# Session scores on one core: two of five row parts get a second buffer, the attention dots become one accumulating operation per row, and the order of the parts and of two small products changes

## The chip, the cores and the metric

The kernel runs on one core of a Trainium2 chip. The metric is the device time of one execution in microseconds, from the start to the end of the program as the runtime measures it; the median of three runs stands for a kernel. The core has five engines with queues of their own: PE (TensorE, matrix products), DVE (VectorE), ACT (ScalarE), POOL (GpSimd) and SP (SyncE, which here issues transfers). They meet through semaphores.

## The reference, cut to what matters

A table of 37,501 items with 128 numbers each is smoothed twice over a graph of 450,000 edges. Then 1,024 sessions of 50 items are summed up by an attention, and each session is scored against the whole table.

```python
g = _global_item_conv(item_emb, rows, cols, adj_values, LAYERS)   # two rounds of segment_sum
hidden = g[items]
seq_hidden = jnp.take_along_axis(hidden, alias_inputs[:, :, None], axis=1)
sess = seq_hidden.sum(axis=1)
q = sess @ Wq.T + bq
k = seq_hidden @ Wk.T + bk
v = seq_hidden @ Wv.T + bv
att = jnp.einsum('bd,bld->bl', q, k) / jnp.sqrt(jnp.asarray(DIM, jnp.float32))
w = jax.nn.softmax(att, axis=-1)
sess_emb = jnp.einsum('bl,bld->bd', w, v)
select = W_K * _normalize(sess_emb)
g_norm = _normalize(g)
scores = select @ g_norm.T
```

All of it is in fp32; the output has 1,024 rows of 37,501 scores, 153.6 MB.

## The kernel before, in words

The program has three stages: the edges are sorted (to about 2,000 us), the two rounds of the graph sum run (to about 10,740 us), and the table is normalised and turned, and the sessions are scored (the rest, some 830 us). The change touches the last stage alone.

There the 1,024 sessions are taken as 8 groups of 128, one session to a partition. A group's 50 rows are kept as 5 **parts** of 10 rows each (`seq_part(parity, x)`, 128 partitions x 10 x 128 numbers). Part 0, the head, has two buffers, one for even and one for odd groups; parts 1 to 4, the body, have one each. For a group the engines do this:

- POOL gathers each of the 50 rows with one indirect transfer (line 582), in the order of the parts. A wait ahead of each part keeps it from writing into a buffer that is still read: parts 1 to 4 of a group wait until the same part (and the one ahead of it) of the previous group has been mixed, the head until the group two before is done with.
- DVE adds the rows up (`add_part`: lines 1454 and 1456 for the parts, 1458 and 1460 to put them together), spread between its copies of scores.
- PE turns the sum (`turn_sum`, line 705), makes the query (`make_q`, line 709), and the query times the key matrix, called qk (`make_qk`, line 714). DVE copies the turned sum between the first two (line 1465), ACT adds the bias between the last two (`bias_q`, line 949).
- DVE (`attend`) multiplies each part by qk (line 1469, into a buffer `prod`) and sums the products of each row (line 1471); that gives the 50 attention values `att`. Some small operations and an exponential of ACT (`exponentials`, line 953) follow, then each part is multiplied by its weights and folded in half (lines 1481 and 1484).
- PE mixes the weighted rows, part by part (`mix`, line 721, 10 recorded matmuls for a part), and the rest (lines 727 to 732) makes the vector `select_t` against which the table is scored.

The scoring of one group is a **pass**: 12 turns over three slots of 1,024 columns and a tail of 637, that is 37 chunks; a full chunk is four recorded matmuls of line 739. Each chunk goes from PSUM by a copy (slots 0 and 2 on ACT, line 969; slot 1 on DVE, line 1499) into one of three staging buffers, and from there to memory by a transfer that SP issues.

The attention of group g + 1 is worked between the chunks of the pass of group g, at places written out by hand. On PE: `turn_sum`, `make_q` and `make_qk` after the slots 0, 1 and 2 of turn `MEET` = 6, the mixing after the slots of turn `MIX_TURN` = 10, two parts at a time, the rest in turn 11. On DVE: the parts are added after its copies of turns 0, 1, 2, 4 and 5 (`SUM_AFTER`), and all of `attend` follows then. ACT waits for the attention values ahead of its copies of turn `EXP_TURN` = 9. Each engine works its queue in the order written, so a wait there holds back all that stands behind it.

Of the kernel before, what the change touches and what calls it, by code (L numbers as in the profile page):

```python
# [9 lines left out]
ALU = mybir.AluOpType  # L10
ACT = mybir.ActivationFunctionType
AX = mybir.AxisListType

P = 128
# [79 lines left out]
PART = 10  # L94
PARTS = LENGTH // PART
SCORE_COLS = 1024
SCORE_SLOTS = 3
# [83 lines left out]
def bass_graph_session_scores(  # L181
# [13 lines left out]
    with ctx:  # L195
# [48 lines left out]
        def by_block(x):  # L244
# [16 lines left out]


        emb_part = side[:, 0:EMB_BLOCKS * DIM].rearrange("p (j d) -> p j d", d=DIM)
        NW = NORM_BLOCKS * DIM
        squares = [side[:, k * NW:(k + 1) * NW].rearrange("p (j d) -> p j d", d=DIM) for k in range(2)]
        normed = [side[:, (2 + k) * NW:(3 + k) * NW].rearrange("p (j d) -> p j d", d=DIM) for k in range(2)]
        row_scale = work[:, (PARTS + 1) * PART * DIM:(PARTS + 1) * PART * DIM + BLOCKS]
        out_stage = [side[:, k * SCORE_COLS:(k + 1) * SCORE_COLS] for k in range(SCORE_SLOTS)]
        sess_sum, part_sum, turned, q_t, select = (
            side[:, TURN_COLS + k * P:TURN_COLS + (k + 1) * P] for k in range(5))  # L270

        def seq_part(parity, x):

            at = (parity if x == 0 else x + 1) * PART * DIM
            return work[:, at:at + PART * DIM].rearrange("p (l d) -> p l d", d=DIM)

# [9 lines left out]

        prod = patterns[:, :].rearrange("p (l d) -> p l d", d=DIM)
        picked_i = room[:, 12288 + PART * DIM:12288 + PART * DIM + S + 2 * LENGTH].bitcast(I32)
# [32 lines left out]

        spare = (PARTS + 1) * PART * DIM + BLOCKS
        assert spare + P <= 8192
        select_t = [side[:, small:small + P], work[:, spare:spare + P]]
        att, prob = side[:, small + 128:small + 178], side[:, small + 178:small + 228]
        qk = side[:, small + 228:small + 229 + DIM]
        tiny = sb("tiny", [P, 8], F32)
# [78 lines left out]
        head_in = [sem(f"head_in{k}") for k in range(2)]  # L406
        body_in = [sem(f"body_in{k}") for k in range(PARTS - 1)]
        att_step = sem("att_step")
        sess_summed = sem("sess_summed")
        sess_turned = sem("sess_turned")  # L410
# [125 lines left out]
        def _(pool):  # L536
# [33 lines left out]
            def _(i):  # L570
                for parity in range(2):
                    g = i * 2 + parity
                    groups = held(pool, g + 1)
                    mixed = [held(pool, g * PARTS - PARTS + (x + 1 if x else 0)) for x in range(PARTS)]
                    for x in range(PARTS):
                        pool.wait_ge(g_written, 16 * (len(PIECES) + 1))
                        pool.wait_ge(indices_ready, groups)


                        wait_past(pool, seq_mixed, mixed[x])  # L580
                        for l in range(PART):
                            pool.indirect_dma_start(  # L582
                                seq_part(parity, x)[:, l, :], None, g_table,
                                bass.IndirectOffsetOnAxis(group_items[parity][:, x * PART + l:x * PART + l + 1], 0),
                            ).then_inc(body_in[x - 1] if x else head_in[parity], 16)


        @block.tensor
        def _(pe):
# [126 lines left out]
            def mix(g, parity, parts):  # L716

                for x in parts:
                    pe.wait_ge(seq_weighted, g * PARTS + x + 1)
                    for l in range(PART // 2):  # L720
                        last = pe.matmul(mix_ps, seq_part(parity, x)[:, l, :], ident[:, :], start=(x == 0 and l == 0),  # L721
                                         stop=(x == PARTS - 1 and l == PART // 2 - 1))
                    last.then_inc(seq_mixed, 1)
# [22 lines left out]
            def scores_of(g, parity, more):  # L746
# [8 lines left out]
                if more:  # L755
                    turn_sum(g + 1)
                slot(1, g, parity, MEET)
                if more:
                    make_q(g + 1)
                slot(2, g, parity, MEET)  # L760
                if more:
                    make_qk(g + 1)
                with pe.Fori(MEET + 1, MIX_TURN) as i:
# [237 lines left out]
        def _(dve):  # L1001
# [431 lines left out]

            ATT_STEPS = 3 * PARTS + 2 * (PARTS - 1) + 7

# [10 lines left out]
            def add_part(g, parity, x, step):  # L1446

                if x == 0:
                    dve.wait_ge(head_in[parity], (g - parity) * (8 * PART) + 16 * PART)
                else:  # L1450
                    dve.wait_ge(body_in[x - 1], g * (16 * PART) + 16 * PART)
                rows_of = seq_part(parity, x).rearrange("p l d -> p d l")
# [9 lines left out]
            def attend(g, parity, step, n):  # L1462
# [4 lines left out]
                step(dve.tensor_copy(qk, qk_ps))  # L1467
                for x in range(PARTS):
                    step(dve.tensor_tensor(prod, seq_part(parity, x), qk[:, None, 0:DIM].to_broadcast([P, PART, DIM]),  # L1469
                                           ALU.mult))  # L1470
                    step(dve.tensor_reduce(att[:, x * PART:(x + 1) * PART], prod, AX.X, ALU.add))  # L1471
                step(dve.tensor_scalar(att, att, mean, qk[:, DIM:DIM + 1], ALU.mult, ALU.add))
# [4 lines left out]
                step(dve.tensor_scalar(prob, prob, tiny[:, 5:6], None, ALU.mult))  # L1477
                for x in range(PARTS):

# [78 lines left out]
```

## Time and profile before

| | us |
|---|---|
| median of 3 runs | 11567.76 |
| lowest and highest run | 11565.37, 11589.62 |
| the profiled execution, its own time | 11573.55 |
| its span, from first to last instruction | 11571.8 |
| busy: PE, DVE, ACT, POOL | 6398.9, 7844.8, 1291.1, 7677.8 |

The profile is of one execution; its span is 1.75 us shorter than its own time, and its time is 5.8 us over the median. A timeline row of the section below starts with the start of an instruction (or of a run of like ones) in us from the span's start and its duration in us; then come engine, line, operation, what it writes and reads, a count, and in brackets how long the engine stood idle before it and what ended that idle time. An f32 matmul stands in the trace as two records.

### The profile page before, as it was taken

Reading aid. Unit: us, or ns where it says so; the run is one execution under the profiler, and the core shown is the slowest. Engines: PE = TensorE matmul, PEld = TensorE weight load, DVE = VectorE, ACT = ScalarE, POOL = GpSimd, SP = SyncE. Lnnn points to the kernel's source line nnn. Section 1 sums busy time; section 2 is a strip of 40 time slices with the busy share of each in tenths; the row PEclk is TensorE's granted clock in tenths of the full one; section 3 lists DMA queues with packets and bytes.
Section 4 is the critical chain, followed back from the end, with each engine's and each line's share of the span. In section 5 each row is a group of like instructions: output and inputs, shape, how many; then the busy total and the mean of one; then the engine's idle time right before and its main releaser. Section 6 shows DMA issues by size and latency. Waiting matters only on the chain.

```text
span 11571.8 us, 127488 instructions
## 1 busy us (share of the span) xinstructions
PE 6398.9 (55%) x33706; PEld 5636.8 (49%) x33706; DVE 7844.8 (68%) x18035; ACT 1291.1 (11%) x1188; POOL 7677.8 (66%) x8024
## 2 busy tenths in 40 slices
PE   3011555556555555555555555555555555555588
PEld 3011555555555555555545555555555555555344
DVE  9999999898997555555555555555555555555754
ACT  2433222222220000000000000000000000000434
POOL 0001777777777777777777777777777777777553
PEclk9855777777777777777777777777777777777799
DMA  0000222222222222222222222222222222322376
GB/s 20 0 0 20 54 54 54 53 54 53 53 54 63 62 62 62 61 61 62 62 62 58 58 58 58 59 58 58 58 58 59 58 58 58 95 71 54 121 261 253
DMA packets 801874, 763.19 MB, mean 66 GB/s; under 512 B 520979, under 2 KB 634260, under 8 KB 801430
## 3 DMA queue, kind: packets, MB, share of 16 engines
q0 software_dynamic: 256512, 525.85, 18.0%
q1 hardware_dynamic: 468050, 190.76, 5.8%
q10 hardware_dynamic: 77124, 44.34, 1.3%
q8 instruction: 86, 1.41, 0.1%
q14 instruction: 102, 0.84, 0.0%
HBM read 562.34 MB, written 198.00 MB: 66 GB/s over the span
## 4 chain that ended last, share of the span: by engine, by line
POOL 42%; issue 21%; PE 15%; DMA 11%; DVE 10%; ACT 0%; POOLq 0%; DVEq 0%; ACTq 0%; SPq 0%
POOL room L559 40%; PE banks L660 12%; DMA room<-h_table,edges 6%; DMA room<-in_emb,edges 5%; POOL room L582 2%; DVE table L1172 2%; DVE table L1169 2%; DVE table L1203 1%; DVE table L1206 1%; PE banks L739 1%; DVE table L1191 1%; DVE room L1469 1%; DVE room L1471 1%; PE banks L602 0%; DVE table L1315 0%
## 5 line engine op out<-in xcount | busy, mean ns | idle before, releaser
L660 PE MATMUL banks<-room 128*128 128x128 f32 x30464 | 5514.8, 355 | 4137.4 <-DMA room<-h_table,edges 2040.2
L660 PEld LDWEIGHTS banks<-room 128*128 128x128 f32 x30464 | 5085.2, 261 | 4566.7 <-DMA room<-in_emb,edges 1990.3
L1315 DVE TENSOR_TENSOR table<-table,banks 128x256 f32 x7616 | 3131.5, 411 | 3318.5 <-PE banks L660 3285.9
L559 POOL DMA_INDIRECT room<-in_emb,edges x3808 | 3659.3, 961 | 2264.4 <-DMA tile_place<-tile_places 1104.5
L559 POOL DMA_INDIRECT room<-h_table,edges x3808 | 3620.5, 951 | 1177.3 <-issue 1037.7
L1290 DVE TENSOR_SCALAR room<-row_f,edges 128x256 f32<-128x256 f32 x7616 | 3157.5, 415 | 13.2 <-DMA h_table<-table 9.9
L582 POOL DMA_INDIRECT room<-g_table,room x400 | 396.8, 992 | 333.2 <-PE banks L721 195.3
L932 ACT ACTIVATE room<-table 128x896 f32 (+1 forms) x42 | 39.8, 949 | 4804.9 <-DVE table L1315 4796.4
L739 PE MATMUL banks<-table,room 128*128 (+1 forms) x1184 | 540.4, 611 | 23.6 <-ACT room L969 22.6
L623 PE MATMUL banks<-ident,table 128*128 128x128 f32 x208 | 48.8, 424 | 779.4 <-DVE table L1175 771.5
L623 PEld LDWEIGHTS banks<-ident,table 128*128 128x128 f32 x208 | 40.9, 223 | 785.6 <-issue 454.2
L806 ACT COPY room<-room 128x2048 f32<-128x2048 f32 x164 | 311.4, 1898 | 603.5 <-DVE room L1206 530.9
L739 PEld LDWEIGHTS banks<-table,room 128*128 128x128 f32 x1184 | 226.3, 197 | 292.1 <-issue 263.5
L806 ACT COPY table<-table 128x2048 f32<-128x2048 f32 x151 | 286.7, 1899 | 651.1 <-DVE table L1206 482.2
L838 ACT COPY banks<-room 128x1024 f32<-128x1024 f32 x164 | 169.9, 1036 | 1057.4 <-DVE room L1175 1053.7
L969 ACT COPY room<-banks 128x1024 f32<-128x1024 f32 (+1 forms) x248 | 246.9, 1001 | 305.9 <-PE banks L739 156.0
L915 ACT COPY room<-room 128x50 int32<-128x50 int32 (+1 forms) x10 | 2.1, 219 | 2325.8 <-DVE room L1383 2325.8
L1169 DVE TENSOR_TENSOR table<-table 128x1024 int32<-128x1024 f32 (+2 forms) x204 | 203.4, 1008 | 9.6 <-ACT table L821 6.8
L1172 DVE TENSOR_TENSOR table<-table 128x1024 f32<-128x1024 f32 (+2 forms) x204 | 203.8, 1010 | 0.0
L1175 DVE TENSOR_TENSOR table<-table 128x1024 f32<-128x1024 f32 (+2 forms) x204 | 203.8, 1010 | 0.0
L1175 DVE TENSOR_TENSOR room<-room,banks 128x1024 f32<-128x1024 f32 (+1 forms) x185 | 200.0, 1090 | 0.0
L1172 DVE TENSOR_TENSOR room<-room,banks 128x1024 f32<-128x1024 f32 (+1 forms) x185 | 200.0, 1090 | 0.0
(190 smaller groups left out, 2662.6 us busy)
## 6 DMA issues: line engine op xcount, KB each, us to landing
out_scores<-room SPq DMA_DIRECT2D x288, 512.0 KB, 3.1
room<-in_emb,edges POOLq DMA_INDIRECT x3808
room<-h_table,edges POOLq DMA_INDIRECT x3808
room<-in_emb SPq DMA_DIRECT2D x98, 192.0 KB, 2.6
edges<-sorted_edges SPq DMA_DIRECT2D x952, 12.0 KB
tile_place<-tile_places SPq DMA_DIRECT2D x952, 0.0 KB
h_table<-table ACTq DMA_DIRECT2D x4, 2432.0 KB, 10.5
g_table<-table ACTq DMA_DIRECT2D x4, 2432.0 KB, 11.6
```

The source lines that it names most:

```text
L559: pool.indirect_dma_start(rows[:, q % 4 * QUARTER + t, :], None, source, bass.IndirectOffsetOnAxis(edges[q // 2][:, at:at + 1], 0),).then_ ...
L582: pool.indirect_dma_start(seq_part(parity, x)[:, l, :], None, g_table, bass.IndirectOffsetOnAxis(group_items[parity][:, x * PART + l:x * P ...
L660: last = pe.matmul(product_ps(q, t)[:, h * DIM:(h + 1) * DIM], places[:, (q % 2) * QUARTER + t, h * P:(h + 1) * P], rows[:, q % 4 * QUARTE ...
L739: last = pe.matmul(banks[:, 2 * k + h, 0:w], select_t[parity], table[:, bass.ds(col + 512 * h, w)], start=True, stop=True)
L806: act.copy(vals[z][(s + 1) % 2], vals[z][s % 2]).then_inc(vals_copied[z], 1)
L838: act.copy(uppers_ps.rearrange("p (b h) -> p b h", h=2 ** bit), uppers).then_inc(uppers_copied, 1)
L969: act.copy(out_stage[k][:, 0:width], pair(k)[:, 0:width]).then_inc(taken[k], 1)
L1169: dve.tensor_tensor(above, a, b, ALU.is_lt if w else ALU.is_gt).then_inc(sort_step[z], 1)
L1172: dve.tensor_tensor(d if w else c, a, b, ALU.min).then_inc(sort_step[z], 1)
L1175: highest = dve.tensor_tensor(c if w else d, a, b, ALU.max)
L1290: return dve.tensor_scalar(places[:, (q % 2) * QUARTER + t, :], row_f, e[:, HALF_TILES + at:HALF_TILES + at + 1], e[:, 2 * HALF_TILES + at ...
L1315: dve.tensor_tensor(into, into, product_ps(q, t), ALU.add).then_inc(folds[y] if t < QUARTER - 1 else folded[y][q % 4], 1)
```

## The change

- `DOUBLED = 2`: parts 0 and 1 have two buffers each, parts 2 to 4 one. The buffers of the last stage move inside the tile `room` to make place (part buffers take 7 x 1,280 numbers where they took 6 x 1,280).
- `WEIGHT_ORDER` = 2, 3, 4, 0, 1: DVE weights the parts with one buffer first, and PE mixes them in that order. POOL's waits follow: a part with one buffer waits for its own mixing in the previous group, which is now the first, second or third; parts 0 and 1 wait for the group two before.
- The dots: 50 operations `scalar_tensor_tensor` with `accum_out`, one per row of 128 numbers, in place of five products and five sums. Each waits until the operation two before it is done, and writes its products into one of two small scratch buffers (`dot`); the buffer `prod` goes.
- On PE `make_q` stands right behind `turn_sum`, and `make_qk` follows after slot 1 of turn 6, where it stood after slot 2.

The core of the diff:

```diff
+DOUBLED = 2
+WEIGHT_ORDER = (*range(DOUBLED, PARTS), *range(DOUBLED))
...
         def seq_part(parity, x):
 
-            at = (parity if x == 0 else x + 1) * PART * DIM
-            return work[:, at:at + PART * DIM].rearrange("p (l d) -> p l d", d=DIM)
+            at = (2 * x + parity if x < DOUBLED else x + DOUBLED) * PART * DIM
+            return room[:, at:at + PART * DIM].rearrange("p (l d) -> p l d", d=DIM)
...
-                    mixed = [held(pool, g * PARTS - PARTS + (x + 1 if x else 0)) for x in range(PARTS)]
+                    mixed = [held(pool, (g - 2 if x < DOUBLED else g - 1) * PARTS + WEIGHT_ORDER.index(x) + 1)
+                             for x in range(PARTS)]
...
-                            ).then_inc(body_in[x - 1] if x else head_in[parity], 16)
+                            ).then_inc((head_in[parity], second_in[parity], *body_in)[x], 16)
...
-                        last = pe.matmul(mix_ps, seq_part(parity, x)[:, l, :], ident[:, :], start=(x == 0 and l == 0),
-                                         stop=(x == PARTS - 1 and l == PART // 2 - 1))
+                        last = pe.matmul(mix_ps, seq_part(parity, WEIGHT_ORDER[x])[:, l, :], ident[:, :],
+                                         start=(x == 0 and l == 0), stop=(x == PARTS - 1 and l == PART // 2 - 1))
...
                 if more:
                     turn_sum(g + 1)
+                if more:
+                    make_q(g + 1)
                 slot(1, g, parity, MEET)
                 if more:
-                    make_q(g + 1)
+                    make_qk(g + 1)
                 slot(2, g, parity, MEET)
-                if more:
-                    make_qk(g + 1)
...
-                for x in range(PARTS):
-                    step(dve.tensor_tensor(prod, seq_part(parity, x), qk[:, None, 0:DIM].to_broadcast([P, PART, DIM]),
-                                           ALU.mult))
-                    step(dve.tensor_reduce(att[:, x * PART:(x + 1) * PART], prod, AX.X, ALU.add))
+                for l in range(LENGTH):
+                    wait_past(dve, dotted, g * LENGTH + l - 1)
+                    dve.scalar_tensor_tensor(
+                        out=dot[l % 2], in0=seq_part(parity, l // PART)[:, l % PART, :], scalar=1.0, in1=qk[:, 0:DIM],
+                        op0=ALU.mult, op1=ALU.mult, accum_out=att[:, l:l + 1]).then_inc(dotted, 1)
+                dve.wait_ge(dotted, g * LENGTH + LENGTH)
...
-                for x in range(PARTS):
+                for x in WEIGHT_ORDER:
```

What stands on two engines, in the first pass (the lines of the changed kernel have other numbers: 746 is the scoring, 712 `turn_sum`, 716 `make_q`, 721 `make_qk`, 1477 the dots).

PE before, in turn 6 of a pass; each chunk is two rows here, `taken` is the copy that frees a slot's PSUM, and lines 705, 709 and 714 are `turn_sum`, `make_q` and `make_qk`:

```order
L739 MATMUL banks<-table,room 128x512 [waits taken0]
L739 MATMUL banks<-table,room 128x512
L705 MATMUL banks<-ident,room 128x128 [waits sess_summed]
L739 MATMUL banks<-table,room 128x512 [waits taken1]
L739 MATMUL banks<-table,room 128x512
L709 MATMUL banks<-room,wq_sb 128x128 [waits sess_placed]
L739 MATMUL banks<-table,room 128x512 [waits taken2]
L739 MATMUL banks<-table,room 128x512
L714 MATMUL banks<-wk_sb,room 128x129 [waits q_biased]
```

PE now, at the same place:

```order
L746 MATMUL banks<-table,room 128x512 [waits taken0]
L746 MATMUL banks<-table,room 128x512
L712 MATMUL banks<-ident,room 128x128 [waits sess_summed]
L716 MATMUL banks<-room,wq_sb 128x128 [waits sess_placed]
L746 MATMUL banks<-table,room 128x512 [waits taken1]
L746 MATMUL banks<-table,room 128x512
L721 MATMUL banks<-wk_sb,room 128x129 [waits q_biased]
L746 MATMUL banks<-table,room 128x512 [waits taken2]
L746 MATMUL banks<-table,room 128x512
```

No chunk stands between `turn_sum` and `make_q` any more, and the chunk of slot 2 now stands behind `make_qk`; the wait for the session's sum (`sess_summed`) is where it was.

DVE before, from the last part's sum to the first product and its row sums (`body_in3` is the landing of the last part, `att_step` counts DVE's own steps); the last two rows come five times:

```order
L1456 TENSOR_REDUCE room<-room 128x128 [waits body_in3]
L1460 TENSOR_TENSOR room<-room 128x128 [waits att_step]
L1465 TENSOR_SCALAR room<-banks 128x128 [waits sess_turned]
L1467 COPY room<-banks 128x129 [waits qk_made]
L1469 TENSOR_TENSOR room<-room 128x1280 [waits att_step]
L1471 TENSOR_REDUCE room<-room 128x10 [waits att_step]
```

DVE now, from the last part's sum to the operation behind the dots:

```order
L1463 TENSOR_REDUCE room<-room 128x128 [waits body_in2]
L1467 TENSOR_TENSOR room<-room 128x128 [waits att_step]
L1472 TENSOR_SCALAR room<-banks 128x128 [waits sess_turned]
L1474 COPY room<-banks 128x129 [waits qk_made]
L1477 SCALAR_TENSOR_TENSOR room<-room 128x128 [waits dotted,att_step]
L1477 SCALAR_TENSOR_TENSOR room<-room 128x128 [waits dotted] x49
L1481 TENSOR_SCALAR room<-room 128x50 [waits dotted]
```

Ten operations have become fifty, each with a wait on one of its own kind; in the groups 3 to 6, which run in a loop, a register operation on DVE's queue stands ahead of each as well.

## Rows read from the trace of the kernel before

**Rows 1.** Timeline of PE: first chunks of the first and of the eighth pass
```profile
10886.69 5.80 PE L739 MATMUL banks<-table,room 128*128 128x512 f32 x8 [0.38 <-DVE room L1492]
...
11504.54 5.82 PE L739 MATMUL banks<-table,room 128*128 128x512 f32 x13 [0.87 <-ACT room L969]
```

**Rows 2.** Timeline of PE, one pass and the next one's turn 6
```profile
11107.39 0.47 PE L705 MATMUL banks<-ident,room 128*128 128x128 f32 x1 [9.38 <-DVE room L1460]
...
11113.87 0.39 PE L714 MATMUL banks<-wk_sb,room 128*128 128x129 f32 x2
11114.09 15.62 PE L739 MATMUL banks<-table,room 128*128 x36
11132.08 2.61 PE L739 MATMUL banks<-table,room 128*128 128x512 f32 x4 [2.37 <-ACT room L969]
11134.48 3.46 PE L721 MATMUL banks<-ident,room 128*128 128x128 f32 x20
...
11152.94 32.92 PE L739 MATMUL banks<-table,room 128*128 128x512 f32 x76 [0.86 <-ACT room L969]
11195.64 0.48 PE L705 MATMUL banks<-ident,room 128*128 128x128 f32 x1 [9.77 <-DVE room L1460]
```

**Rows 3.** Timeline of DVE around that wait
```profile
11107.90 0.29 DVE L1465 TENSOR_SCALAR room<-banks 128x128 f32<-128x128 f32 x1 [0.56 <-PE banks L705]
...
11184.06 1.22 DVE L1499 COPY room<-banks 128x1024 f32<-128x1024 f32 x1 [0.21 <-DMA out_scores<-room]
11192.96 2.30 DVE L1456 TENSOR_REDUCE room<-room 128x128 f32<-128x1280 f32 x1 [7.68 <-DMA room<-g_table,room]
```

**Rows 4.** Timeline of POOL: gathers of one group's body and the next one's head
```profile
11138.72 1.88 POOL L582 DMA_INDIRECT room<-g_table,room  x1 [24.54 <-PE banks L721]
11140.90 1.96 POOL L582 DMA_INDIRECT room<-g_table,room  x1 [0.30 <-issue]
...
11189.40 0.95 POOL L582 DMA_INDIRECT room<-g_table,room  x1 [0.30 <-issue]
```

**Rows 5.** Timeline of DVE: the attention of the same group
```profile
11114.62 1.49 DVE L1469 TENSOR_TENSOR room<-room 128x1280 f32<-128x1280 f32 x1
...
11129.85 0.25 DVE L1472 TENSOR_SCALAR room<-room 128x50 f32<-128x50 f32 x1
...
11133.03 0.82 DVE L1484 TENSOR_TENSOR room<-room 128x640 f32<-128x640 f32 x1
11133.78 1.49 DVE L1481 TENSOR_TENSOR room<-room 128x1280 f32<-128x1280 f32 x1
```

**Rows 6.** Groups of DVE by shape: count, busy us, mean ns
```profile
L1469 DVE TENSOR_TENSOR room<-room 128x1280 f32<-128x1280 f32 x40 | 59.7, 1492 | 1.4
L1365 DVE SCALAR_TENSOR_TENSOR room<-room,row_f 128x400 f32<-128x400 f32 x50 | 31.2, 624 | 0.0
L1370 DVE TENSOR_TENSOR room<-room 128x400 f32<-128x400 f32 x50 | 28.9, 577 | 1.7
L1458 DVE TENSOR_TENSOR room<-room 128x128 f32<-128x128 f32 x24 | 7.0, 292 | 0.8
L1474 DVE TENSOR_SCALAR tiny<-tiny 128x1 f32<-128x1 f32 x8 | 1.2, 154 | 0.3
```

**Rows 7.** Timeline of ACT: an accumulating operation, its readout, the next
```profile
11130.57 0.34 ACT L953 ACTIVATE room<-room,tiny 128x50 f32<-128x50 f32 x1 [3.66 <-DVE tiny L1474]
11130.81 0.19 ACT L953 ACTIVATION_READ_ACCUMULATOR room<-room,tiny 128x1 f32 x1
11130.90 0.22 ACT L915 COPY room<-room 128x50 int32 x1
```

**Rows 8.** Windows: length, busy us of PE, PEld, DVE, ACT, POOL, PEclk, DMA share, GB/s
```profile
11107.40:11113.90 6.50, 6.50 (x12) 3.11 (x13) 0.29 (x1) 1.27 (x2) 4.98 (x6) 0.58 0.23 60
11172.00:11186.00 14.00, 13.87 (x33) 5.86 (x31) 6.65 (x7) 4.92 (x6) 10.65 (x12) 1.00 0.95 357
```

**Rows 9.** Chain of waits, its last long piece
```profile
11504.54 63.13 PE banks L739 x148
```

More of the change, by code:

```diff
@@ L260, in bass_graph_session_scores @@
         high_i, low_i = in_room(4096, EDGE_COLS, I32), in_table(0, EDGE_COLS, I32)
+        at = (PARTS + 2) * PART * DIM
+        select_t = [None, room[:, at:at + P]]
+        late = room[:, at + P:at + P + 4096]
+        row_scale = room[:, at + P + 4096:at + P + 4096 + BLOCKS]
+        dot = [room[:, at + P + 4096 + k * DIM:at + P + 4096 + (k + 1) * DIM] for k in range(2)]
+        assert at + P + 4096 + BLOCKS <= 12288 + PART * DIM
         emb_part = side[:, 0:EMB_BLOCKS * DIM].rearrange("p (j d) -> p j d", d=DIM)
         NW = NORM_BLOCKS * DIM
[L265 to L268, printed above, removed]
+        squares = [late[:, k * NW:(k + 1) * NW].rearrange("p (j d) -> p j d", d=DIM) for k in range(2)]
+        normed = [late[:, (2 + k) * NW:(3 + k) * NW].rearrange("p (j d) -> p j d", d=DIM) for k in range(2)]
+        out_stage = [late[:, k * SCORE_COLS:(k + 1) * SCORE_COLS] for k in range(SCORE_SLOTS)]
         sess_sum, part_sum, turned, q_t, select = (
-            side[:, TURN_COLS + k * P:TURN_COLS + (k + 1) * P] for k in range(5))
+            late[:, TURN_COLS + k * P:TURN_COLS + (k + 1) * P] for k in range(5))
         def seq_part(parity, x):
-            at = (parity if x == 0 else x + 1) * PART * DIM
-            return work[:, at:at + PART * DIM].rearrange("p (l d) -> p l d", d=DIM)
+            at = (2 * x + parity if x < DOUBLED else x + DOUBLED) * PART * DIM
+            return room[:, at:at + PART * DIM].rearrange("p (l d) -> p l d", d=DIM)
         row_i = patterns[:, 0:256].bitcast(I32)
@@ L285, in bass_graph_session_scores @@
         filler_i = in_room(12288 + 896, FILLERS, I32)
-        prod = patterns[:, :].rearrange("p (l d) -> p l d", d=DIM)
         picked_i = room[:, 12288 + PART * DIM:12288 + PART * DIM + S + 2 * LENGTH].bitcast(I32)
@@ L320, in bass_graph_session_scores @@
         small = TURN_COLS + 5 * P
[L322 to L326, printed above, removed]
+        select_t[0] = late[:, small:small + P]
+        att, prob = late[:, small + 128:small + 178], late[:, small + 178:small + 228]
+        qk = late[:, small + 228:small + 229 + DIM]
         tiny = sb("tiny", [P, 8], F32)
@@ L406, in bass_graph_session_scores @@
         head_in = [sem(f"head_in{k}") for k in range(2)]
-        body_in = [sem(f"body_in{k}") for k in range(PARTS - 1)]
+        second_in = [sem(f"second_in{k}") for k in range(2)]
+        body_in = [sem(f"body_in{k}") for k in range(PARTS - DOUBLED)]
         att_step = sem("att_step")
+        dotted = sem("dotted")
         sess_summed = sem("sess_summed")
@@ L1431, in _ @@
                 dve.wait_ge(g_turned[k], NORM_CHUNKS // 2)
-            ATT_STEPS = 3 * PARTS + 2 * (PARTS - 1) + 7
+            ATT_STEPS = PARTS + 2 * (PARTS - 1) + 7
             def steps_of(g):
@@ L1446, in add_part @@
             def add_part(g, parity, x, step):
-                if x == 0:
-                    dve.wait_ge(head_in[parity], (g - parity) * (8 * PART) + 16 * PART)
+                if x < DOUBLED:
+                    dve.wait_ge((head_in, second_in)[x][parity], (g - parity) * (8 * PART) + 16 * PART)
                 else:
-                    dve.wait_ge(body_in[x - 1], g * (16 * PART) + 16 * PART)
+                    dve.wait_ge(body_in[x - DOUBLED], g * (16 * PART) + 16 * PART)
                 rows_of = seq_part(parity, x).rearrange("p l d -> p d l")
```

## The prediction

> **What bounds the kernel now.** Only the last stage is touched, so I read it alone: first the timeline of PE, to see how long a pass lasts and where PE stands idle in it; then, for each idle stretch, the engine that its brackets name. The first pass begins at 10886.69 and the eighth at 11504.54 [rows 1]: seven passes of 88.3 us, each with the attention of the next group inside. The eighth has none and is not changed.
>
> In a pass PE has two large holes [rows 2]. The first stands ahead of `turn_sum`: 9.38 and 9.77 us in the two passes shown, 9.6 in the mean. PE waits for DVE's sum of the last part, and DVE in turn has waited 7.68 us for that part's rows to land [rows 3]. The rows come late because of POOL: it begins the body of a group only when the second part of the group ahead has been mixed (11138.72), and then has 40 gathers to issue, the last at 11189.40 [rows 4]. So the loop that sets the pass is: mixing, 40 gathers, sum, query, dots, weights, mixing. The second hole is 2.37 us ahead of the chunk at 11132.08 [rows 2], where ACT is held by the exponential, that is by the dots on DVE; that chunk takes 1.72 at full clock, and mixing begins at 11134.48, 0.68 after its end. Together PE stands 3.05 us for the attention values and weights.
>
> **The change, part by part.**
>
> *Second buffer and order of parts.* Off the loop go the ten gathers of part 1: they are issued with the head's, while nothing waits for them. The body is 30 gathers, and it may begin when the first part is mixed instead of the second. DVE needs 2.27 us a part for the weights (1.49 and a gap, and 0.75 from one start to the next [rows 5]), so POOL begins near 11136.5. Beside DVE's weights two gathers took about 2.2 us each from start to start, the others 1.25 [rows 4]. With three slow ones that gives 6.6 + 27 x 1.25 = 40.4 us; the last one starts near 11175.6 and lands 3.6 later (as 11189.40 to 11192.96 [rows 3, 4]), at 11179. Then the gathers aren't late any more: DVE ends its copy of turn 5 at 11184.06 + 1.22 = 11185.3 [rows 3], 6 us behind that. What is next late is DVE itself: 2.30 for the last sum, 0.29 for the addition and the gaps bring `sess_summed` at 11188.0, while PE has ended its chunk at 11152.94 + 32.92 = 11185.9 [rows 2]. A wait of 2.1 us stays: 9.6 - 2.1 = **7.5 us less** a pass. That cover of 6 us is what makes the figure: each us by which the gathers are later than that comes back as a us of the pass.
>
> *The dots.* Before: ten operations from 11114.62 to 11129.85, 15.2 us [rows 5]. After: 50 operations of 128 numbers, at d us each from start to start. The trace of before has no accumulating operation on DVE, so d is bounded. Below: a product of two 128x128 operands takes 0.292 [rows 6], and an operation that doesn't wait for the one ahead starts 0.07 before that one ends (11133.03 + 0.82 against 11133.78 [rows 5]), so 0.22. Above: each waits out its predecessor with a gap of 0.03, costs the 0.047 more that the three-operand form takes on 400 numbers (624 against 577 [rows 6]), and the readout of the accumulator is one more smallest operation of 0.154 with a gap: 0.55. The nearest row to a readout is ACT's: it is an instruction of its own of 0.19, but it lies half under its main operation, and the next one starts before it ends (11130.57, 11130.81, 11130.90 [rows 7]), so it adds nearly nothing. I take **d = 0.32**: 0.22 from start to start, 0.05 for the form, 0.05 for the readout. That is 16 us, 0.8 more than before; the fifty small waits are on the operation two before and hide under the one between, as does the register operation in the loop.
>
> *What that does to PE.* From the end of `make_qk` (11113.87 + 0.39 = 11114.3) to the first mixing it took 20.2 us [rows 2], of which 15.2 were dots, so 5.0 the rest (exponential, weights of one part). PE had 10 chunks to do meanwhile, 17.1 us. Now the chunk of slot 2 lies behind `make_qk` too: 11 chunks, 18.8 us. The stall becomes 50 d + 5.0 - 18.8 = 50 d - 13.8, which is 2.2 at d = 0.32 instead of 3.05: **0.85 less**.
>
> *`make_q` right behind `turn_sum`.* Between them DVE copies the sum: PE's operation starts at 11107.39, the copy ends at 11107.90 + 0.29 [rows 2, 3]. A chunk used to cover that; now PE stands there: **0.8 more**. Who is queued behind it is the chunk of slot 1, nothing else.
>
> *Clock.* After the long wait PE ran at a granted clock of 0.58 from 11107.4 to 11113.9, between its levels of 1.2 and 2.4 GHz [rows 8]; 42% of 6.5 us, 2.7, are lost there. After the wait of 2.37 four records took 2.61 where 1.73 is usual [rows 2], 0.9 lost. If a wait of 2.1 costs what the one of 2.37 did, 1.8 comes back; other passes may lose less, so I take **1.2 less**.
>
> *Transfers.* The gathers now lie under more of the pass. With them 76 records took 32.92 us, 0.433 each [rows 2], at a DMA share of 0.95 and 357 GB/s [rows 8]; in the eighth pass, without gathers, 148 took 63.13, 0.4266 each [rows 9]. Over the other 72 records that is **0.5 more**.
>
> *At nothing:* the moved buffers, and the second part's gathers in themselves: 50 gathers are 66 us of POOL's pass, which has 80. *Once:* the first group's attention stands alone, 0.8 more for its dots.
>
> **The sum.** -7.5 - 0.85 + 0.8 - 1.2 + 0.5 = -8.25 a pass, seven times -57.75, and 0.8 back: -57. The profiled execution took 11573.55, which gives 11516.5; it lay 5.8 above the median, against which I forecast: 11567.8 - 57 = **11511**. Since d enters each pass and the first group, the gain is 57 + 400 (0.32 - d), and it is zero at d = 0.46.
>
> **The rivals.** *Fast dots* (d at most 0.276): the readout is hidden and the operations overlap. The stall before mixing is gone, and with it the clock lost there (0.9) and the 0.7 us for which mixing runs at DVE's pace: -12 a pass, and 1 to 4 in the first group. -86 to -89, about 11480. For it: the overlap in [rows 5] and [rows 7]. Against it: each operation now has a semaphore of its own.
>
> *Dear dots* (d from 0.41): this is the case that ends slower. Each accumulation holds the engine until the accumulator is read, or runs at half rate. PE then stands before mixing for 50 d - 13.8. Half rate would be one more of the 1.04 ns per number ((1492 - 292) / (1280 - 128) [rows 6]), 0.133: d = 0.45, gain 4, about 11564. The full upper bound, 0.55, gives -35, about 11603. It decides from d = 0.46. For it: no row shows this form. Against it: the three-operand form on 400 numbers runs at 1.08 of the two-operand one, not at 1.7 [rows 6]. The Trainium skill ("Vector Engine (DVE) Microarchitecture Reference", "Points that are easy to get wrong") says that this kind of operation with two sources in SBUF that aren't bf16 runs at half throughput, since no port is left for the accumulator. By that rule the time would be about 11564; the rows without an accumulator speak against it, and no run so far has one with it.
>
> *POOL starved by the dots.* In the new order some 8 of the 20 gathers ahead (parts 0 and 1) fall beside the dots and weights: POOL is through with the body at 11177 and issues 12 more by the first dot near 11192. At 2.2 us each, as beside the weights [rows 4], they end at 11210, ahead of the next body (11136.5 + 80 = 11216.5), and cost nothing. Held until the weights are done (near 11221), they'd end at 11231, 14.5 late; 6 are covered, 8.5 come back: the pass is as long as before, about 11567. The Trainium skill ("SBUF — State Buffer", "Who interferes with whom") has the later of the two fully blocked where VectorE reads two SBUF operands and GpSimd reads SBUF; the rows show gathers that double, not ones that stop. This is also the case in which the change doesn't do what it says, since the body's rows are late again.
>
> **Chances.** The forecast (d from 0.28 to 0.40) 0.55, fast dots 0.20, dear dots 0.17, starved POOL 0.08. A measurement of this kernel tells about 0.2% (23 us) from no change. Faster by more: nearly all of the forecast and the fast dots, 0.73. Within 0.2%: dear dots from 0.41 to 0.51 with 0.08, starved POOL with 0.07, 0.02 of the forecast, 0.17. Slower: 0.10. The range reaches from the fast dots with no wait left ahead of `turn_sum` (89 and some 6 more) to d = 0.50: 11473 to 11585.
>
> **What would show it.** In the new trace: the wait ahead of `turn_sum` near 2 us, with DVE's copy and sum as its end and no idle time of DVE for the last part's landing; 50 operations of near 0.32 from start to start; a stall of near 2 ahead of the first mixing; POOL's body begun within 1 us of the first part's mixing; a pass of 80 us. It would be wrong if d is past 0.4, if the gathers ahead take over 3 us each, or if the chunks themselves run over 0.44 a record all through.

## The result, and the profile after

The changed kernel takes 11474.44 us in the median of four runs (11470.84 to 11476.4), the kernel before 11569.43 in its four (11565.37 to 11589.62). The ratio is 0.9916, with a 95% interval of 0.9901 to 0.9931: 0.84% less, some 95 us, where 0.5% was forecast. The time lies on the lower edge of the stated range and by the ratio just outside it; the direction was right, the size 1.7 times what was forecast, and the case that came was the rival called fast dots (11480).

The gain is in the seven passes. On PE's timeline of the changed kernel (line 746 scores) the first and the eighth pass begin here, as in [rows 1]:

```profile
10877.62 35.54 PE L746 MATMUL banks<-table,room 128*128 128x512 f32 x76 [0.38 <-DVE room L1501]
...
11401.85 63.12 PE L746 MATMUL banks<-table,room 128*128 128x512 f32 x148 [0.87 <-ACT room L976]
```

Seven passes take 524.2 us, 74.9 each, against 88.3: 13.4 less, 94 in all. The first group's attention, from its `turn_sum` to its `turn_select`, is 4.5 shorter as well (32.5 against 37.0). One pass on PE, to set beside [rows 2] (712 is `turn_sum`, 716 `make_q`, 721 `make_qk`, 728 the mixing):

```profile
11104.27 5.42 PE L746 MATMUL banks<-table,room 128*128 128x512 f32 x12 [0.86 <-ACT room L976]
11111.37 27.73 PE L746 MATMUL banks<-table,room 128*128 x64 [1.68 <-ACT room L976]
11140.24 0.33 PE L712 MATMUL banks<-ident,room 128*128 128x128 f32 x1 [1.14 <-DVE room L1467]
11140.95 0.49 PE L716 MATMUL banks<-room,wq_sb 128*128 128x128 f32 x2 [0.38 <-DVE room L1472]
11141.28 1.88 PE L746 MATMUL banks<-table,room 128*128 128x512 f32 x4
11143.00 0.39 PE L721 MATMUL banks<-wk_sb,room 128*128 128x129 f32 x2
11143.22 19.05 PE L746 MATMUL banks<-table,room 128*128 128x512 f32 x44
11162.10 2.65 PE L728 MATMUL banks<-ident,room 128*128 128x128 f32 x20
```

The wait ahead of `turn_sum`, 9.8 us before, is 1.1. After it the chunk runs at full clock: 1.88 for four records, where the kernel before has 3.62 behind the long wait (first row below, its line 739). In the window from 11139 to 11144 the granted clock (the last figure but two, 1.00) is the full one, where [rows 8] have 0.58 at the same place:

```profile
11107.65 3.62 PE L739 MATMUL banks<-table,room 128*128 128x512 f32 x4
```

```profile
11139.00:11144.00 5.00, 3.47 (x12) 1.83 (x12) 1.89 (x5) 2.76 (x4) 3.78 (x5) 1.00 0.94 348
```

Eleven chunks run without a break up to the mixing; the 2.37 us for which ACT was waited for are gone. A break of 1.7 stands at 11111, early in the pass, where ACT's copy waited for a transfer of scores. It stands in this pass and in one other of the seven (1.52 at 11035).

Why the wait is short is seen on DVE (line 1508 copies scores, 1463 and 1467 make the last sum) and on POOL (line 589), beside [rows 3] and [rows 4]:

```profile
11136.39 1.23 DVE L1508 COPY room<-banks 128x1024 f32<-128x1024 f32 x1 [1.39 <-DMA out_scores<-room]
11137.53 2.33 DVE L1463 TENSOR_REDUCE room<-room 128x128 f32<-128x1280 f32 x1
11139.90 0.29 DVE L1467 TENSOR_TENSOR room<-room 128x128 f32<-128x128 f32 x1
```

```profile
11088.29 1.38 POOL L589 DMA_INDIRECT room<-g_table,room  x1 [11.16 <-PE banks L728]
11089.97 1.95 POOL L589 DMA_INDIRECT room<-g_table,room  x1 [0.30 <-issue]
11092.23 1.96 POOL L589 DMA_INDIRECT room<-g_table,room  x1 [0.30 <-issue]
11094.50 0.94 POOL L589 DMA_INDIRECT room<-g_table,room  x1 [0.30 <-issue]
...
11126.97 0.94 POOL L589 DMA_INDIRECT room<-g_table,room  x1 [0.30 <-issue]
...
11146.96 0.98 POOL L589 DMA_INDIRECT room<-g_table,room  x1 [0.30 <-issue]
...
11164.16 1.38 POOL L589 DMA_INDIRECT room<-g_table,room  x1 [11.17 <-PE banks L728]
```

DVE's last sum follows its copy at once and waits for no gather. The body's last gather, its thirtieth, starts at 11126.97; with the 3.6 us that one took to land before [rows 3, 4], the rows are there at 11130.6 by this estimate, 7 us ahead of DVE. POOL is through with all 50 gathers and then idle for 11 us. Slow gathers as in [rows 4] are there again (1.38, 1.95 and 1.96), beside DVE's weights.

The dots, beside [rows 5] and [rows 6]; first the timeline of DVE, then its groups by shape:

```profile
11143.84 0.29 DVE L1477 SCALAR_TENSOR_TENSOR room<-room 128x128 f32<-128x128 f32 x1
11144.06 0.08 DVE L1477 DVE_READ_ACCUMULATOR room<-room 128x1 f32 x1
11144.06 0.29 DVE L1477 SCALAR_TENSOR_TENSOR room<-room 128x128 f32<-128x128 f32 x1
```

```profile
L1477 DVE SCALAR_TENSOR_TENSOR room<-room 128x128 f32<-128x128 f32 x400 | 86.0, 284 | 0.9
L1477 DVE DVE_READ_ACCUMULATOR room<-room 128x1 f32 x400 | 31.9, 80 | 0.0
```

Each operation is two instructions, the readout being one of its own of 0.08 us. It starts together with the next operation (11144.06, both). From start to start a dot takes 0.213 us, a group's 10.7; e9 below shows that the readout is next to nothing of it. The next wait on DVE shows that the dots are off the path: the exponential, which comes when ACT reaches it in its queue, keeps DVE 2.8 us.

```profile
11082.35 0.16 DVE L1485 RECIPROCAL tiny<-tiny 128x1 f32<-128x1 f32 x1 [2.78 <-ACT room L960]
```

### The profile page after: what moved, and what is told of

The parts are those of the page before. It is cut to its first block, busy times and chain, and to the rows that moved or that the text cites. A ratio compares the mean times of both kernels' runs of the same rounds, so it can differ in the third digit from the quotient of the medians.

```text
span 11469.0 us, 128374 instructions
## 1 busy us (share of the span) xinstructions
PE 6399.0 (56%) x33706; PEld 5647.2 (49%) x33706; DVE 7816.1 (68%) x18755; ACT 1291.8 (11%) x1188; POOL 7678.2 (67%) x8024
## 4 chain that ended last, share of the span: by engine, by line
POOL 41%; issue 21%; PE 16%; DMA 11%; DVE 10%; ACT 1%; POOLq 0%; DVEq 0%; SPq 0%; ACTq 0%
POOL room L565 41%; PE banks L667 12%; DMA room<-in_emb,edges 5%; DMA room<-h_table,edges 5%; PE banks L746 2%; DVE table L1179 2%; DVE table L1176 2%; DVE table L1210 1%; DVE table L1213 1%; DMA out_scores<-room 1%; DVE table L1198 1%; PE banks L609 0%; PE banks L630 0%; DVE room L1490 0%; DVE table L1322 0%
## 5 line engine op out<-in xcount | busy, mean ns | idle before, releaser
L746 PE MATMUL banks<-table,room 128*128 (+1 forms) x1184 | 516.8, 592 | 9.6 <-ACT room L976 9.3
```

The lines of the kernel that those rows point to most:

```text
L746: last = pe.matmul(banks[:, 2 * k + h, 0:w], select_t[parity], table[:, bass.ds(col + 512 * h, w)], start=True, stop=True)
```

## The experiments

The theory: before, mixing, 40 gathers, last sum, query and dots form one loop that sets the pass. The second buffer takes gathers out of it; the dots count only as far as they, with 5.0 us of other work, outlast the 18.8 us of PE's 11 chunks between `make_qk` and the mixing, that is by dots - 13.8; now PE's own work sets the pass. The rivals give the whole gain to one part, or hold that order or place of the products matter. Pass lengths below are means of the seven intervals from one group's `turn_select` to the next: 88.07 before (10885.83 to 11502.32), 74.69 after (10876.76 to 11399.62). They are the finer measure, since the moment at which the first pass begins differs by up to 23 us between profiles; the difference is there already at the first `turn_sum` (10844.24 in the changed kernel, 10866.9 in e7), and its cause was not looked for. The passes of one kernel differ by 1.3 to 4.8 us among themselves, so a mean of seven is uncertain by some 0.2 to 0.7 (an estimate: their spread over the root of 7).

Each ratio is to runs of the kernel before in the same series (medians 11568.24 to 11570.11). All times came within 5 us of what the theory gave, or inside its range.

| kernel | dots, us a group | pass, us | time, us | ratio to before, interval |
|---|---|---|---|---|
| before | 15.2 | 88.07 | 11569.43 | 1 |
| changed | 10.7 | 74.69 | 11474.44 | 0.9916 (0.9901 to 0.9931) |
| e1, before with new dots | 10.7 | 84.39 | 11540.84 | 0.9975 (0.9966 to 0.9985) |
| e2, 72 dots | 15.3 | 77.34 | 11499.52 | 0.9940 (0.9923 to 0.9956) |
| e3, 100 dots | 21.3 | 83.57 | 11545.35 | 0.9979 (0.9970 to 0.9989) |
| e4, chained dots | 16.8 | 78.08 | 11503.51 | 0.9947 (0.9930 to 0.9963) |
| e5, natural order | 10.7 | 75.14 | 11478.81 | 0.9920 (0.9906 to 0.9934) |
| e6, products late | 10.7 | 73.79 | 11470.51 | 0.9914 (0.9900 to 0.9928) |
| e7, sums early | 10.7 | 73.99 | 11467.31 | 0.9910 (0.9895 to 0.9925) |
| e8, both | 10.7 | 73.15 | 11463.03 | 0.9908 (0.9893 to 0.9923) |
| e9, no readout | 10.5 | 75.59 | 11477.69 | 0.9920 (0.9904 to 0.9937) |

**e1: the new dots alone, in the kernel before.** The scratch buffers take the place of `prod`.

```diff
-                for x in range(PARTS):
-                    step(dve.tensor_tensor(prod, seq_part(parity, x), qk[:, None, 0:DIM].to_broadcast([P, PART, DIM]),
-                                           ALU.mult))
-                    step(dve.tensor_reduce(att[:, x * PART:(x + 1) * PART], prod, AX.X, ALU.add))
+                for l in range(LENGTH):
+                    wait_past(dve, dotted, g * LENGTH + l - 1)
+                    dve.scalar_tensor_tensor(
+                        out=dot[l % 2], in0=seq_part(parity, l // PART)[:, l % PART, :], scalar=1.0, in1=qk[:, 0:DIM],
+                        op0=ALU.mult, op1=ALU.mult, accum_out=att[:, l:l + 1]).then_inc(dotted, 1)
```

> The kernel before with the new dots alone (50 accumulating operations of 0.213 us, 10.7 us in place of 15.2), one buffer for parts 1 to 4, old order. Theory (in the kernel before, mixing, 40 gathers, sum and dots form one loop, so a us off the dots is a us off the pass until PE's own 10 chunks, 17.1 us, set the mixing): the stall ahead of the mixing goes from 3.05 to 0, the wait ahead of turn_sum stays near 9.6; the pass falls from 88.3 to 84 to 85, the time to 11535 to 11545. Rival (the long wait for the gathers takes back what the dots give): pass 88, time 11562 to 11568.

Measured: 11540.84, a pass of 84.39. On PE the stall ahead of the mixing is gone (the 40 records of ten chunks run through, and the mixing, line 722, follows); the wait ahead of `turn_sum` (line 706) stays. It is 9.1 to 10.1 in five passes; in this pass and one other, where PE has a break of about 2 us early on and so comes later, it is 6.6 and 6.3. All seven give 60.2 us against 67.6 before:

```profile
11109.22 0.48 PE L706 MATMUL banks<-ident,room 128*128 128x128 f32 x1 [6.60 <-DVE room L1461]
...
11116.03 17.33 PE L740 MATMUL banks<-table,room 128*128 x40
11133.20 2.65 PE L722 MATMUL banks<-ident,room 128*128 128x128 f32 x20
```

```profile
PE banks L705 <- DVE room L1460: 67.6, 7, 10.5
PE banks L706 <- DVE room L1461: 60.2, 7, 10.1
```

The dots alone are worth 3.7 a pass, some 27 us, and the gathers don't take it back: the theory holds.

**e2: 72 dots, as long as the old ones.** The same loop with 72 operations, the row being `m % LENGTH`:

```diff
-                for l in range(LENGTH):
-                    wait_past(dve, dotted, g * LENGTH + l - 1)
+                for m in range(72):
+                    l = m % LENGTH
+                    wait_past(dve, dotted, g * 72 + m - 1)
...
-                dve.wait_ge(dotted, g * LENGTH + LENGTH)
+                dve.wait_ge(dotted, g * 72 + 72)
```

> The changed kernel with 72 accumulating operations in each group, the first 22 rows worked twice, so that the dots last 15.3 us, as long as the ten operations they replaced. It is the changed kernel with the second buffer and the order, but without the shorter dots. Theory (stall ahead of mixing = dots - 13.8): stall 1.5, with the mixing at DVE's pace and some clock lost a pass of 77.5 to 78.5 instead of 74.9; time 11474 + 7 x 3 + 4.7 = 11500. Rival (the dots are hidden, the buffers alone made the gain): pass 74.9, time 11479.

Measured: 11499.52, a pass of 77.34. The stall is there, in two pieces, for ACT ahead of the last chunk and for DVE inside the mixing:

```profile
11111.96 1.98 PE L746 MATMUL banks<-table,room 128*128 128x512 f32 x4 [1.12 <-ACT room L976]
11113.80 1.38 PE L728 MATMUL banks<-ident,room 128*128 128x128 f32 x10
11116.06 1.38 PE L728 MATMUL banks<-ident,room 128*128 128x128 f32 x10 [0.88 <-DVE room L1494]
```

So with dots as long as before, the buffers, the order and the place of the products together are worth 10.7 a pass; the shorter dots add 2.7 on top. From e1 and e2: alone 3.7 and 10.7, together 13.4, nearly the sum. Some 0.6 of the 2.7 is clock: in three of e2's seven passes (after waits of 1.63, 1.99 and 1.32 ahead of `turn_sum`) PE takes 3.7 to 4.5 us from `turn_sum` to `make_qk`, in the other four, after waits of 0.5 to 1.5, 2.76. The granted clock was 0.66 after the wait of 1.99 and 1.00 after one of 1.46; what decides it these runs don't show.

```profile
11088.60:11093.60 5.00, 4.27 (x10) 2.29 (x11) 0.58 (x2) 1.37 (x3) 3.78 (x5) 0.66 0.92 342
11168.00:11171.00 3.00, 2.55 (x9) 1.40 (x10) 0.31 (x2) 1.38 (x2) 2.32 (x3) 1.00 0.96 367
```

**e3: every dot twice.** As e2 with 100 in place of 72.

> The changed kernel with every dot worked twice, 100 operations of 0.213, 21.3 us a group. Theory (stall = dots - 13.8 = 7.5, beside it mixing at DVE's pace, 0.7, and a lower clock after the stall, 1 to 2): pass 84 to 85, time 11474 + 7 x 9.6 + 10.7 = 11550, 0.2% below the kernel before: the break-even forecast near 23 us of dots. Rival (the gathers of parts 0 and 1 are held up by the longer dots, POOL starved): body late, pass over 90, time over 11590.

Measured: 11545.35, a pass of 83.57. The stall is one wait for ACT, and POOL's gathers beside the dots take 0.97 instead of 0.94:

```profile
11121.96 3.78 PE L746 MATMUL banks<-table,room 128*128 128x512 f32 x4 [7.13 <-ACT room L976]
```

```profile
11104.01 0.97 POOL L589 DMA_INDIRECT room<-g_table,room  x1 [0.31 <-issue]
11105.28 0.97 POOL L589 DMA_INDIRECT room<-g_table,room  x1 [0.30 <-issue]
...
11128.65 1.83 POOL L589 DMA_INDIRECT room<-g_table,room  x1 [22.40 <-PE banks L728]
```

The stall by the prediction's rule is 21.3 - 13.8 = 7.5; 7.1 was measured (7.0 in the mean). POOL is through at 11106 and waits 22 us: nothing starves it. The gain left at 0.426 us for each row of a group is 23 us (the ratio 0.9979); the prediction's line, 57 + 400 (0.32 - d), gives 15 there.

**e4: each dot waits for the one just ahead.**

```diff
-                    wait_past(dve, dotted, g * LENGTH + l - 1)
+                    wait_past(dve, dotted, g * LENGTH + l)
```

> The changed kernel in which each dot waits for the one just ahead of it, not the one before that. It measures what the overlap of neighbours is worth. Theory (a waiting operation starts 0.03 after the end of the one ahead, readout included): 0.33 from start to start, 16.5 us of dots, stall 2.7, pass 79, time 11508. Rival (the wait costs nothing, since the operation proper ends 0.07 before its record does): 0.22, pass 75, time 11474.

Measured: 11503.51, a pass of 78.08. From start to start 0.335 us; on PE a stall of 2.2:

```profile
11078.00 0.29 DVE L1477 SCALAR_TENSOR_TENSOR room<-room 128x128 f32<-128x128 f32 x1
11078.22 0.08 DVE L1477 DVE_READ_ACCUMULATOR room<-room 128x1 f32 x1
11078.34 0.29 DVE L1477 SCALAR_TENSOR_TENSOR room<-room 128x128 f32<-128x128 f32 x1
```

```profile
11096.92 3.09 PE L746 MATMUL banks<-table,room 128*128 128x512 f32 x4 [2.21 <-ACT room L976]
```

The wait on the operation two before is what makes the dots short: a chained dot costs 0.12 us more, which here is 29 us of time. This kernel has about the dots that were forecast (d = 0.32, 11511), a little longer, and yet it gains 65 us, where the prediction's line, 57 + 400 (0.32 - d), gives 51. So the dots don't explain the whole of the miss; the section on why the prediction missed has the rest.

**e5: the parts weighted and mixed from 0 to 4, the second buffers kept.**

```diff
-WEIGHT_ORDER = (*range(DOUBLED, PARTS), *range(DOUBLED))
+WEIGHT_ORDER = tuple(range(PARTS))
```

> The changed kernel with the parts weighted and mixed in the order 0 to 4; the second buffers stay. POOL may then begin the body of a group only when the third part is mixed instead of the first, some 4.5 us later against PE's next chunk. Theory (the gathers have a cover: in the changed kernel the last rows land about 7 us before DVE comes to them, so 4.5 us later costs nothing): pass 74.9, time 11474, within 5. Rival (the order makes part of the gain, each us later is a us of the pass): pass 78 to 79, time 11500.

Measured: 11478.81, a pass of 75.14; 0.45 more is within the uncertainty of the two means. Two of its passes lose clock after waits of 1.52 and 1.32, as in e2 (3.60 and 4.41 us from `turn_sum` to `make_qk` instead of 2.76); that is some 0.4 in the mean of a pass. POOL begins the body later, and its last gather starts 8.2 us ahead of DVE's last sum; with 3.6 for the landing, 4.6 us of cover are left by the same estimate, 2.4 less than in the changed kernel:

```profile
11097.51 1.69 POOL L589 DMA_INDIRECT room<-g_table,room  x1 [13.02 <-PE banks L728]
...
11134.47 0.95 POOL L589 DMA_INDIRECT room<-g_table,room  x1 [0.30 <-issue]
```

```profile
11142.67 2.32 DVE L1463 TENSOR_REDUCE room<-room 128x128 f32<-128x1280 f32 x1
```

With the second buffers in place, the order of the parts is worth nothing that can be measured: the gathers are early enough without it. What the order alone would do, without the buffers, was not run.

**e6: the products at their old places.**

```diff
+                slot(1, g, parity, MEET)
                 if more:
                     make_q(g + 1)
-                slot(1, g, parity, MEET)
+                slot(2, g, parity, MEET)
                 if more:
                     make_qk(g + 1)
-                slot(2, g, parity, MEET)
```

> The changed kernel with the query product and its product with the key matrix back at their old places, after slots 1 and 2 of turn 6. Theory (with dots of 10.7 us the mixing has 3.1 us to spare; one chunk of 1.7 less of cover is still free, and the wait of 0.4 for the turned sum is hidden again): pass 74.5, time 11471, 3 us faster. Rival (the new place is what lets the mixing run without a stall): pass 76 to 77, time 11485.

**e7: the last two parts added one turn earlier.**

```diff
-SUM_AFTER = {0: 0, 1: 1, 2: 2, 4: 3}
+SUM_AFTER = {0: 0, 1: 1, 2: 2, 3: 3, 4: 4}
...
                 if more:
-                    add_part(g + 1, 1 - parity, PARTS - 1, step)
                     attend(g + 1, 1 - parity, step, n)
```

> The changed kernel with the fourth and fifth part added after the copies of turns 3 and 4 instead of 4 and 5, so that the session's sum is ready before PE asks for it. Theory (what is left of the wait ahead of the sum's turning, 1.1 us a pass, is DVE's last copy and sum, not the gathers, which land 7 us earlier): the wait goes, pass 73.8, time 11467. Rival (the rows of the last part aren't there yet after turn 4, or the copy of turn 5 comes later and holds PE): pass 75 or more, time 11474 to 11480.

**e8: both.**

> The two edits of the early sums and the late products together. Theory (both waits, 1.1 and 0.4 us, go in each of seven passes): pass 73.4, time 11464, 0.1% under the changed kernel. Rival (one of the two takes the other's cover): time as the better of the two alone, 11467, or as the changed kernel.

Measured: 11470.51, 11467.31 and 11463.03, passes of 73.79, 73.99 and 73.15. The waits of PE from 10880 to 11385 (engine, line, releaser, us in total, times, longest), first of the changed kernel, then of e6, then of e8; 712 is `turn_sum`, 716 `make_q`, 728 the mixing:

```profile
PE banks L746 <- ACT room L976: 8.4, 8, 1.7
PE banks L712 <- DVE room L1467: 7.4, 7, 1.8
PE banks L716 <- DVE room L1472: 2.7, 7, 0.4
```

```profile
PE banks L712 <- DVE room L1467: 8.2, 7, 1.7
PE banks L746 <- ACT room L976: 5.4, 7, 0.9
```

```profile
PE banks L746 <- ACT room L976: 6.5, 10, 0.9
PE banks L728 <- DVE room L1493: 6.5, 12, 0.9
```

In e6 the row of 716 is gone, in e7 that of 712, in e8 both; in e8 some of it comes back as waits around the mixing (6.5 against 2.3 in the changed kernel). It takes both edits for that: in e6, where `make_qk` is as late, those waits are 2.5. Against the kernel before, each of the three is clearly faster. Against the changed kernel they are 0.03% to 0.1% faster, which the intervals don't tell apart; that the waits are gone is what the traces show, and of the shorter passes only that of e8, by 1.5, is clear of the spread. Nor does the time exclude the rival for e8, that it is no better than the better edit alone (11467). e8 has the lowest median of this study, 0.92% under the kernel before.

**e9: the same operations with no accumulator output.** The attention values are zero, so every row of a session has the same weight and the scores are others.

```diff
...
+                step(dve.memset(att, 0.0))
...
-                        op0=ALU.mult, op1=ALU.mult, accum_out=att[:, l:l + 1]).then_inc(dotted, 1)
+                        op0=ALU.mult, op1=ALU.mult).then_inc(dotted, 1)
```

> The changed kernel with the same 50 three-operand operations but no accumulator output; the attention values are set to zero by one small operation instead, so every row gets the same weight. It measures the readout. Theory (the readout of 0.08 lies wholly under the tail of its operation): 0.21 from start to start still, pass 74.9, time 11474. Rival (the readout adds its 0.08 to each operation): 0.13 to 0.14 from start to start, 6.7 us of dots instead of 10.6; the pass stays at 74.9 since the dots don't set it, the first group's attention is 3.7 shorter, time 11470.

Measured: 50 operations in 10.47 us, 0.209 from start to start.

```profile
11070.86 10.47 DVE L1478 SCALAR_TENSOR_TENSOR room<-room 128x128 f32<-128x128 f32 x50
```

The readout is worth under 0.01 us an operation (0.213 against 0.209). The pass, 75.59, is not told apart from the changed kernel's.

## Why the prediction missed, step by step

The sum forecast 8.25 us less a pass; 13.4 came, 5.1 more. The terms as PE's timelines show them, in means of seven passes (e6 stands in where the order of the products has to be held fixed):

| term, us a pass | set down | measured |
|---|---|---|
| wait ahead of `turn_sum` (9.65 to 1.06) | -7.5 | -8.6 |
| dots: from `make_qk` to `make_emb`, one chunk of 1.72 taken off after (32.60 to 29.02) | -0.85 | -3.6 |
| place of `make_q`: from `turn_sum` to the mixing (21.22 in e6 to 21.91) | +0.8 | +0.7 |
| clock after the wait: from `turn_sum` to `make_qk` in the old order (6.17 to 3.83 in e6) | -1.2 | -2.3 |
| transfers: from `turn_select` to the end of the chunk ahead of `turn_sum` (35.38 to 35.83) | +0.5 | +0.45 |

They add up to the 13.4.

- **The loop and the second buffer: right.** The gathers were the late arrival, ten of them left the loop, and DVE's copy and sum took their place as the end of the wait. Forecast were 2.1 us left of 9.6; the rows show 1.1 in the mean (7.4 over seven). The forecast took the distance between PE and DVE from a pass before: there PE ended its chunk 0.6 behind DVE's copy (11185.9 against 11185.3 [rows 2, 3]), in the pass shown above 1.5 behind it (11139.10 against 11137.62).
- **The dots: the step that failed.** The term d was taken as 0.32 us and is 0.213. The three parts of the 0.32 were 0.22 from start to start, which is right, and 0.05 for the three-operand form and 0.05 for the readout, which are both nothing (a record of 0.284 against 0.292 of the two-operand addition of the same size [rows 6], and e9). The nearest row to the readout, ACT's [rows 7], had said "nearly nothing", and the text said so as well; then 0.05 was put on with no row behind it. By the prediction's own rule the stall is then 50 x 0.213 - 13.8, below zero, and the pass that of the fast dots. This is 2.7 of the 5.1 us; the wait and the clock hold 1.1 each.
- **A loss counted twice.** The 0.68 between the chunk at 11132.08 and the mixing is no wait of PE: no idle time stands ahead of the mixing, the chunk ran at a lower clock. It went into the stall (3.05) and, within the 0.9, into the clock that the fast dots were to give back. The lower clock itself cost nothing there: in the kernel before the four records behind the wait of 2.37 took from 1.99 to 3.68 us, yet from `make_qk` to `make_emb` each of the seven passes took 32.6. That fits a PE that goes at the pace of DVE's weights; in the pass with the 1.99 it waits 0.88 for them.
- **The rule for the stall, dots - 13.8: right in the slope.** e2, e4 and e3 have dots of 15.3, 16.8 and 21.3 us and stall 1.1, 2.2 and 7.1 ahead of the last chunk in the passes shown; the rule gives 1.5, 3.0 and 7.5. The break-even, 23 us of dots by the prediction, is not far off: at 21.3 there are 23 us of gain left, where the line gives 15.
- **The place of `make_q`: nearly right.** 0.8 was set down and 0.7 is measured, of which 0.38 is a wait and the rest time of `turn_sum` and `make_q` that overlaps with chunks in e6.
- **The clock: mis-sized.** 1.2 us were to come back, and 2.3 did: behind the waits of 0.5 to 1.8 that are left the changed kernel loses nearly nothing (2.75 to 3.00 from `turn_sum` to `make_qk` in all seven passes). That is in part luck: e2 and e5, with waits of the same length, lose 0.8 to 1.7 in some passes.
- **Transfers: the size right, not the reason.** The chunks still run at 0.433 a record, and did so before where no gather was issued as well (36 records in 15.62, 0.434 [rows 2], while POOL stood idle for 24.54 [rows 4]). What was added is the two early breaks of 1.5 and 1.7, where the kernel before has one of 0.6: 0.4 a pass. e1, with the gathers where they were before, has two as well (1.90 and 2.05), so they aren't shown to come from the gathers.
- **The rivals.** Dear dots: the Trainium skill's rule of half throughput for this form ("Vector Engine (DVE) Microarchitecture Reference", "Points that are easy to get wrong") doesn't hold here; 128 numbers take 0.213 us from start to start with an accumulator and 0.209 without. At half of the rate that the prediction took from [rows 6] they alone would be 0.27, by an estimate. Starved POOL: gathers beside the dots take 0.97, even with twice as many (e3), so the full blocking that the Trainium skill states ("SBUF — State Buffer", "Who interferes with whom") wasn't seen. Beside the long products of the weights they take 1.95, as before. Fast dots: -12 a pass was its price, -13.4 came. That its time, 11480, lies so near is in part luck: it has 4.65 for stall, mixing and the clock lost there, where 3.6 came, and 1.1 too little each for the wait and for the clock behind it.

## What to carry to other kernels

In a loop that several engines close, give the second buffer to as many parts as bring the transfer ahead of its reader: here two of five did it, and 2.4 us less of cover cost nothing (e5). Their order and the old places of the products were each taken back by itself (e5, e6); both at once, one buffer less and a third part with two buffers were not tried. For a row of small operations on one engine, what decides is whether each waits for its neighbour: with a wait on the one two before and two scratch buffers, 128 numbers took 0.213 us, chained 0.335 (e4). And where the rows put a price at nearly nothing, put it into the sum as nothing and keep the caution for the range.

## What the runs showed of the hardware

- A readout of DVE's accumulator is an instruction of its own of 0.08 us that starts together with the next operation and adds under 0.01 us between operations that wait for the one two before (0.213 with it, 0.209 without, e9).
- Short operations with two operands in SBUF (128 numbers, 0.28 us each, back to back) slowed a gather beside them from 0.94 to 0.97 us; the weights (1,280 and 640 numbers, 1.49 and 0.82 us) to 1.95. Which feature of the long ones makes the difference was not tried.
- After waits of 0.5 to 1.8 us PE kept its full clock, or nearly, in the changed kernel (1.00 from 11139 to 11144, after 1.1), and after 9.4 it ran at 0.58 in the kernel before [rows 8]. In between the length of the wait alone doesn't tell: in e2 the clock was 0.66 after 1.99 and 1.00 after 1.46, in e5 0.75 after 1.52 (11144.5 to 11150), and after seven equal waits of 2.37 in the kernel before, four records took from 1.99 to 3.68 us.
